# All five engines' step sequences laid anew, TensorE's filler steps taken out

**Trace summary.** One profiled execution on the slowest core, in us unless ns is written; L12 is line 12 of the kernel. 1 busy time (PEld: TensorE's weight loads), 2 busy tenths in 40 slices (PEclk: granted clock), 3 DMA queues, 4 the chain that ended last, 5 costly groups with the idle time before them and its releaser, 6 DMA issues. The chain is left out here.

```text
span 812.3 us, 12171 instructions
## 1 busy us (share of the span) xinstructions
PE 690.8 (85%) x4422; PEld 409.4 (50%) x4422; DVE 619.0 (76%) x1083; ACT 410.1 (50%) x832; POOL 391.0 (48%) x475
## 2 busy tenths in 40 slices
PE   6468878997999889989899989989889888978477
PEld 2234536555655555545654565555644565445124
DVE  1385295897779986888879976998699787984592
ACT  1223532962468363854378254844387237833542
POOL 6522140793239543773339623864367203910591
PEclk7568998998899999899999989999999999999799
DMA  5221400640026300650045201640055003200320
GB/s 137 66 115 37 137 1 9 196 170 8 1 55 216 117 1 6 201 172 11 2 123 193 72 1 30 203 143 8 2 181 183 18 9 122 91 8 1 135 74 14
DMA packets 41241, 66.40 MB, mean 82 GB/s; under 512 B 8041, under 2 KB 30398, under 8 KB 38846
## 3 DMA queue, kind: packets, MB, share of 16 engines
q1 hardware_dynamic: 39006, 64.58, 24.9%
q10 hardware_dynamic: 2176, 1.05, 0.5%
HBM read 57.68 MB, written 7.86 MB: 81 GB/s over the span
## 5 line engine op out<-in xcount | busy, mean ns | idle before, releaser
L586 POOL TENSOR_TENSOR shared<-u,bcrow 128x512 f32<-128x512 f32 x128 | 204.8, 1630 | 74.2 <-DVE u L952 36.9
L963 DVE TENSOR_TENSOR_SCAN shared<-ps_f,shared 128x512 f32<-128x512 f32 x128 | 151.1, 1209 | 8.5 <-ACT ps_f L733 4.4
L865 DVE TENSOR_REDUCE mx<-ps_s 128x2 f32<-128x512 f32 (+1 forms) x192 | 124.9, 685 | 38.6 <-PE ps_s L1005 36.8
L1005 PE MATMUL ps_s<-stack_mem 72*128 72x128 bf16 (+3 forms) x1024 | 140.6, 253 | 12.4 <-DVE mx L865 6.2
L1005 PE MATMUL ps_y<-shared,ident 128*128 128x512 f32 (+1 forms) x288 | 124.8, 564 | 19.4 <-DVE shared L972 17.7
L733 ACT ACTIVATE ps_f<-delta,amat 128x255 f32<-128x255 f32 x256 | 111.3, 477 | 34.1 <-DVE shared L963 33.6
L1005 PEld LDWEIGHTS ps_s<-stack_mem 74*128 74x128 bf16 (+1 forms) x1024 | 81.2, 100 | 69.2 <-DVE mx L865 15.9
L670 ACT ACTIVATE probs<-ps_s 128x512 f32<-128x512 f32 x192 | 104.2, 598 | 18.2 <-PE ps_s L1005 18.1
L1005 PE MATMUL ps_y<-zero_bf 128*128 128x512 bf16 x419 | 109.7, 388 | 2.0 <-DVE zero_bf L806 1.1
L551 POOL TENSOR_TENSOR rstd<-mv,cst 128x2 f32<-128x2 f32 x32 | 8.4, 262 | 170.5 <-DVE mv L786 170.5
L1005 PEld LDWEIGHTS ps_y<-shared,ident 128*128 128x128 f32 x288 | 50.5, 191 | 62.1 <-issue 30.2
(11 more groups left out here) (213 smaller groups left out, 1044.0 us busy)
## 6 DMA issues: line engine op xcount, KB each, us to landing
bcrow<-bc_dram SPq DMA_DIRECT2D x64, 512.0 KB, 4.2
stack_mem<-stack_dram SPq DMA_DIRECT2D x96, 192.0 KB
stack_dram<-parts SPq DMA_DIRECT2D x24, 256.0 KB, 5.9
x_tm<-in_L_attn_x_dram ACTq DMA_DIRECT2D x8, 128.0 KB, 3.4
xb<-in_L_attn_x_dram SPq DMA_DIRECT2D x8, 128.0 KB, 2.1
out_dram<-y_out SPq DMA_DIRECT2D x8, 128.0 KB, 2.2
fmem<-in_L_attn_conv_w_dram SPq DMA_DIRECT2D x1, 512.0 KB
lmem<-in_L_ffn_W_dram SPq DMA_DIRECT2D x2, 256.0 KB
```

The source lines that it names most:

```text
L586: G.tensor_tensor(bx[:, j % 2, c], u[:, c].unsqueeze(1).to_broadcast([P, 2, T]), bcrow[:, j % RING, 0], ALU.mult).then_inc(bx_sb, 1)
L865: V.tensor_reduce(mx[:, a, min(i, 1), hd[0]:hd[-1] + 1:2], ps_s[:, n % 2].rearrange("p (h n) -> p h n", h=len(hd)), AX.X, ALU.max).then_in ...
L963: V.tensor_tensor_scan(hs[:, j % HB, c].rearrange("p n t -> p (n t)"), ps_f[:, c, :], bx[:, j % 2, c].rearrange("p n t -> p (n t)"), 0.0, ...
L1005: return nc.tensor.matmul(o, lhsT, rhs, start=start, stop=stop, **kw)
```

**Old kernel.**

| | before |
|---|---|
| median time of 3 runs | 819.67 us (811.2 to 821.59) |
| span of the profiled execution | 812.3 us |
| TensorE matmul busy | 690.8 us (85%), 4422 matmuls |
| of it matmuls of zeros | 419 matmuls, 109.7 us |
| VectorE busy | 619.0 us (76%) |
| ScalarE busy | 410.1 us (50%) |
| GpSimd busy | 391.0 us (48%) |
| mean granted clock of TensorE | 0.943 |

**Task.**

```
x = layernorm(x + attention(x))      # softmax(q k^T) v and softmax(lines J lines^T) v_geo, gated
x = layernorm(x + fp4_ffn(x))        # silu(xq @ gate) * (xq @ up), rounded again, @ down
x = layernorm(x + mamba(x))          # conv, silu, h_t = a_t * h_(t-1) + b_t over 256 steps, 16 states
x = layernorm(x + lora_ffn(x))       # gelu(x @ (W1 + s*m1)^T + b1) @ (W2 + s*m2)^T + b2
```

**Patch.** The five strings are replaced. Each has as many letters of each block as before, in another order, except TensorE's, from which all 203 letters w are gone (990 letters become 787). The ten opening matmuls of zeros and those inside the first preparation stay. No step itself is changed.

```diff
--- before.py
+++ after.py
@@ -38,43 +38,41 @@
 
 ORDER = {
     "sp": """
-        ppppppccpccpcppppcccrrprcpcrrpprrrrpplcccrrcrpprrcpprrrrppllcrcpcrprcrrppcrrrrppllcccrrpcrprrpcp
-        rrrrppllcrccrprpccrrpprrrrppllcrpcrrcrrpcppcrrrrppllcccrrrrrccrrrrllrrrrrrrrrlll
+        pppppppcccccpppppccpcrrrcrrcprrrpprplpcccrrrrppcrcrlrprprpplccpcprrrrrcpcrrrrpplpplpcccrrrrccrrr
+        pprrppllcccrrrrrccrrrppprpppllppcccrrrcrcrrpprrrpllpcccrrrrcrcrrrrllrrrrrrrlrrll
     """,
     "pool": """
-        xppcppppppccnpppffpuuuuuuuuuuuuuuucumcnoppllffcppuuuuuuuuuuuuuuuumncopplplffpuuuuucuuuuuuuuuucum
-        nopplffppuuuuuuuuuuuuuuumulcncoppllpffpmuuuuuuuuuuuuuuuuccnoppllffmppuuuuuuuuuuuucuuuunoclffuuuu
-        umuuuuuuuuuuuclnolffuuuuuuuuuuuuuuuumloll
+        xppppcppppccnppffpmpcuuuuuuuuuuuuuuuucnoplpplffpmcuuuuuuuuuuuuuuuucnolppplffpuuuuuuuuuuuuuucuumc
+        nolppffpplmuuuuuuuuuuuuuuuuccnolppffpmclpuuuuuuuuuuuuuuuucnoplpffppcmluuuuuuuuuuuuuuuucnolffcuuu
+        uuuuuuuuuuuumunollfflmuuuuuuuuuuuuuuuuoll
     """,
     "act": """
...
     """,
     "dve": """
-        ppxxpxxxxxxpccccccccccccccccccccccccccNnccnncffcfffpccccpfffffccfccfmcccccccmcccccccmmssssssssss
-        sssssssssssNsnsssccnoocncfocfcfffpccllpfffffxcclccfcfcmcccccmcccccccmmssssssssssssssssssssNssnss
-        slnocnoccfccfcofffpccpllfffffcclfccfcmcccccclmcccccccmmssssssssssssssssssssssNnnsssnfoffffoccocc
-        ccplplfffffcclfccfccmcccccccmcccccccmmssssssssssssssssssssNssnlsssnocconfoccffffplpcclccffffflcc
-        fccfmcccccccmcccccccmmsssssssssssssssssssssNsnsssnnoccolofccccfpfffccpllfffffcclfccfcmccccccmccc
-        cccclmmssssssssssssssssssssssNsssnonccnfofccofffccllccfffffcclccfccfmcccccccmcccccmmssssssssssss
-        sssssssssNsnsssnonfffffolofllffffffmlmmmssssssssssssssssssssssssslooollll
+        ppxxpxxxpccccccccccccccccccccccccccxNxxnnccnfffffcccccpfffffpcccfccfmcccccccmccccmccmcssssssssss
+        sssssssNsssnssnssnsfffoffoccoccccplplfffffcclccfccfcmclcccccmccccccmmcsssssssssssssssssNsssssnss
+        snonffffofcoccccclcplpfffffcclcfccfmccclccccmccccccmmcssssssssssssssssssNssnssnssnsffofffococccc
+        llfffffplpccfccfmcccccccmcccmccccccmcssssssssssssssxNssssssssnssslnocconffofffccclcclpfffffplccf
+        ccfcmcccccccmccccccmmcsssssssssssssssssNsssnsssnsnsfffoffcoccclcocflcclpffffccplfccfcmcccccccmcc
+        ccclmmcsssssssssssNsssssssssssnsssnocconffoffflcccclfffffcclccfccfmcccccccmccccccmmcssssssssssss
+        sssssssNsnsssnsnsfffoffoolflflfffffmllmmmsssssssssssssssssssssssssooollll
     """,
     "pe": """
-        pppppppxppppppxxccwwccccwccccccwcccccccpccccccccccccccccccccccccccccwccccccwcNccccnpccnnpcpwwpcp
-        pccwwffccffwwwwwwwwwwwpwfccfwccwcccmmmccmccmccmmccwccccccccccccccccccsccwwccccsccsccccsNccccswww
-        wcsnsnpccnpsspopccpwwclcccplfflffcclwwwwwwlpwwlfcwcfwcccwwwwwwwmccmmmccmccmccmccwccccccccccccccc
-        cccccccssccccccssNccccscsnswnnsspccowccpcpcpccwwpwplwflfwwlfflwwwlcpclfwwwfccwwwwwcccmcmmcmccmcc
-        mcccmcccccccccccccccccsccccsccccsccccNsccccscssnpwwnpnwppsspccwwowffpclcwcclfflwwlccwwlplfccwfww
-        ccwwwwwwccmcmmccmccmccmccmccwwcccwcccccccccccccsccccsccccsccccwsNccccscspnsnpnsspccowpccppwwwlwl
-        ccfflccffwwlwwwwcplcwlfwfwccwwwcccmwmmccmccmccmwccmccwccccccccccccccccsccccsccccccccNssccccsscnp
-        snnccwsspoppccwwplcclwwwccwpwwfflfflpwwwccwwlwwlfwfwccwcccwmcmcmmccmccmccmccwccccccccccccccccccc
-        cccssccwNsccsccscccccssnssnnccowwwwwccwclwcwflflccfflwwlwwcclfccfwcccwwwwwwmccmmccmccmccmmwccccc
-        cccccccccccccwccccccsNsccsccccssccccscsnnnsswwwwwwoffffllwwwwllwwwwlwwwfwwflwwwmmmmwmmwmsswsswws
-        swwwsssowwwwwlwwwwlllllwwwwwww
+        pppppppppppppccccccccxccccxcccccccxpccccccccccccccccccccccccccccccccccccccNcnnncccpppfccfccffppp
+        ccfcfcccccpmmccmmccmccmmccccccccccccccccccsccccccsccsccccNccccccscpsnsnpnpspsspccopffcclcclffcll
+        lplcfccfccccmccmcmmccmccmmcccccccccccccccsccccccccscccNccccsccccscccsnpssnpnsscpopppfccfclcclcff
+        lcclllpfcfcccccmmccmmccmccmccmcccccccccccccccccsccccccsNcccccsscccccccsnsnpnpssspopcfcpfclcclflf
+        lllpfccfcccpmccmmcccmccmmccccmcccccccccccccccccccccscccsscNcccccccccsscccsnspnsnsccpopppccllfccf
+        clffplcllcffccpccmccmmccmccmccmmccccccccccccccccccsccccccccNscccsccccsccccnsnnssssppccofcfcpccff
+        lplccplpccllflfcccpcmccmccmmccmccmccmccccccccccccccccccccccssNccsccccsccccccssnsnsnsccolcclffccl
+        ffcclllfccfcccccmmccmmccmccmmcccccccccccccccccscccccccsccccccssccccscNccnnnssssofflffllllfflmmmm
+        mmmsssssssssollllll
     """,
 }
 
```

More of the change, by code:

```diff
@@ L46 @@
-        nopplffppuuuuuuuuuuuuuuumulcncoppllpffpmuuuuuuuuuuuuuuuuccnoppllffmppuuuuuuuuuuuucuuuunoclffuuuu
-        umuuuuuuuuuuuclnolffuuuuuuuuuuuuuuuumloll
+        xppppcppppccnppffpmpcuuuuuuuuuuuuuuuucnoplpplffpmcuuuuuuuuuuuuuuuucnolppplffpuuuuuuuuuuuuuucuumc
+        nolppffpplmuuuuuuuuuuuuuuuuccnolppffpmclpuuuuuuuuuuuuuuuucnoplpffppcmluuuuuuuuuuuuuuuucnolffcuuu
+        uuuuuuuuuuuumunollfflmuuuuuuuuuuuuuuuuoll
     """,
     "act": """
-        ppppppppppppppxpcxpxpccccpccccccccccccccccccccccpnpppppfpfpfcmmmmpmmccccscccsccsccsscsccccsscccs
@@ L51 @@
[L51 to L55, removed]
+        ppppppppppppppppxcxxppccccccccccccccccccccccccccnpppffppcppfmpmpmmmmsscccccscccscsscccccccssccss
@@ L56 @@
+        ccccscscccsspssnpppppffclplpfmmpmmmmssccccccccsssccsccscscccscccsscccscccsscsspnpppppflfplpfcmmm
+        pmmmcssccccccsccssscccccscsccsccsssccccccscsssnppppflflpppfpcmmpmmmmssccccsccscccccsscscccscsscc
+        cccsccssscccssnppppplcfflppfmpmmpmmmsscccccsccsccccsscccccsscscsccccssscccscssnpfpcfplpppplfpmmm
+        pmmmssccccccsccccsscccscccssscsccccssccccssscsnlcfflfmmmmmmsscccccccsscscscccccccssccsscccsscccs
+        sccssnffllfmmmmmmssssssssssssssssll
     """,
     "dve": """
-        ppxxpxxxxxxpccccccccccccccccccccccccccNnccnncffcfffpccccpfffffccfccfmcccccccmcccccccmmssssssssss
```

**Predicted.** No engine was taken as full by its own work; much of TensorE's work is a chain with VectorE, each waiting for the other. 819.7 - 8 (zeros removed) + 12 (clock in sequences) + 8 (tail) = 832 us, range 798 to 868.

**Effect.** Run time went up by 1.2%.

The changed kernel takes 826.78 us (median of 4 runs, 825.54 to 830.52) against 819.23 us before (median of 4, 811.2 to 821.59). The ratio is 1.0118, 95% interval 1.0065 to 1.0171: slower by more than the measurement is uncertain, by less than 2%. The profiled execution has a span of 825.1 us, 12.9 us over the 812.3 us of before, more than the 7.5 us between the medians. So single profiles are read here for where time goes, and medians and ratios for how much. A few executions of a kernel took over 1.5% longer than its fastest one; the medians count them, the ratios don't. A ratio is not the quotient of the two medians shown, and the kernel before, run again beside the experiments, had medians of 814.37, 814.51 and 817.16 us, so runs of different experiments are compared here by their ratios to it.

The account below looks back on a forecast made before the run.

Parts of the forecast that it names:

- The clock falls more often: In the sequences, without zeros: about one more 10 us stretch at 1.2 GHz for each sequence.
- What that costs: In each sequence's added slow stretch, some 1.5 of 4.8 us reach the path: 8 times 1.5 is 12 us.
- 8 us that the zeros give back: On TensorE, removed zeros mostly filled idle time; real steps get back 1 us a sequence, 8 us in all.
- The tail: At the kernel's end, a bare chain with about 10 us of short matmuls: 1.2 GHz adds some 8 us.
- The new orders, counted as neither better nor worse: Across the kernel, the new step orders were given no gain or loss and called the widest unknown.
- The route named for the other side: Attention's output earlier in the scan saves 3 us a sequence of VectorE idle, clock unchanged: near 795 us; faster 0.20.
- That zeros and orders add up: Over the whole kernel, removed zeros and new orders were separate terms of one sum, the orders adding nothing.

Follow-up runs that it names:

- run 19: No label but part of "run 19 times": the unchanged kernel before, executed 19 times beside three of the experiments, 811.39 to 827.61 us.

**Why the prediction was right, and which of its terms were not.**

The prediction said 832 us, 798 to 868; measured were 826.78 us and a ratio of 1.0118 (1.0065 to 1.0171). The time and the direction came out. Of its three outcomes it held slower by over 2% for the likeliest (0.44), and what came was the middle one, within 2% (0.36). That the total came out is luck: two large errors cancelled, a cost of the clock about 25 us too small and a gain of the new orders of about 28 us that was put at nothing.

The main cause of the outcome: without the zeros TensorE's clock is at 1.2 GHz for far longer, and in the old orders that costs 4.6% (856.51 us with the zeros taken out alone, ratio 1.0458, about 295 us at 1.2 GHz instead of 93 us); the new orders of the steps give 3.4 points of it back (1.0118, 267 us at 1.2 GHz), and 1.2% are left. The same end is reached the other way round: the new orders with all zeros kept took 827.38 us (1.0117), and taking the zeros out of them then cost nothing. So neither change has a price of its own; what is shown is the price of each beside the other.

- **The clock falls more often.** Predicted was about one more stretch of 10 us at half clock for each sequence, 80 us in all. With the zeros taken out alone the mean clock went from 0.943 to 0.828, which is 2 x 0.172 x 858.6 = 295 us at 1.2 GHz, 203 us more. The direction held, the amount was two and a half times the guess.
- **What that costs.** Predicted were 12 us for the sequences and 8 us for the tail, less 8 us that the zeros give back: 12 us net. Measured were some 37 us (4.58% by the ratio; by the medians of that experiment, 856.51 and 814.37 us, 42 us). This is the mis-sized term. Of the 46 us between the two profiles 32 lie in the seven stretches with feed-forwards and Mamba's projections, where TensorE and VectorE wait for each other in turn, 4.6 us a sequence instead of 1.5 us less 1 us. With zeros kept at both ends and removed between, the old orders still took 849.34 us, so it is the middle that pays. The 8 us that real steps get back were never measured in the old orders; in the new ones, 154 steps of zeros fewer in the middle gave 9 us (827.38 to 818.32 us).
- **The tail.** Predicted were 8 us; it grew from 19.4 to 24.3 us. Its four groups of matmuls on the chain (ps_f, ps_n, ps_v, ps_s) went from 1.98 + 1.08 + 0.88 + 2.07 = 6.01 us to 3.78 + 2.00 + 1.72 + 3.80 = 11.30 us. The mechanism was right, and 10 us of matmuls were too many: those that aren't zeros were busy for 7.1 us of the tail before (14.48 less 7.39 us) and for 13.1 us after. Even this size isn't firm, as the same instructions of the new orders' tail, without zeros, took 22.5 us in another profile.
- **The new orders, counted as neither better nor worse.** This step failed. They are worth 1.0458 - 1.0118 = 3.4% or 28 us without zeros. The route named for the other side, attention's output brought earlier into the scan, is what they do; what was not seen is that its gain is needed to pay for the clock. With all zeros kept, the same orders are worth nothing and cost 1.2% (827.38 us). With 22 steps of VectorE (the sum behind attention, its statistics, the first rounding steps) put back behind the gating of the ending sequence (the product of the scan's sums with silu(g)), the kernel took 846.11 us instead of 826.78 us. So 19 us hang on this early start: the steps ran in time in which VectorE otherwise waits for TensorE's last sums (16.9 us of such waits against 2.4 us). These are more steps than the 13 that the new orders had moved ahead of it, so the 19 us are no share of the 28.
- **That zeros and orders add up** was taken for granted by treating them as separate terms. They don't: the same 203 steps of zeros are worth 37 us in the old orders and nothing in the new ones (827.38 us with all of them back, ratio 1.0117), and 49 of them, at both ends alone, bring the new orders to 818.32 us, a ratio of 1.0016 (0.9973 to 1.0058).

The Trainium skill, "TensorE: Matmul & The Clock Gate", section "Terms", puts the penalty of a throttled clock at the throttled time times (1 - K/N), a half here. By it, as an estimate, the 203 us more at 1.2 GHz would cost 101 us. For TensorE's own work the trace agrees: with the zeros taken out alone the matmuls that aren't zeros took 678.4 us instead of 581.1 us, 97 us more. The kernel's time grew by 37 us only; there the measurement decides. Two of VectorE's waits for TensorE in the feed-forwards grew by 15 us in sum (18.6 to 34.0 us).

Open is why the scans take 360 us in the new orders with any zeros, against 347 us before. VectorE's moved steps alone don't explain it, as 360.8 us stayed with them moved back. GpSimd's products for the scan waited for their loaded rows for 27.0 us in the kernel before and for 58 to 65 us in the five profiles of the new orders, which fits; but they waited 56.4 us too in the old orders with zeros at both ends, whose scans took 353.7 us. Nor was it tried which of the zeros in the middle cost the new orders their 1%.

**What to carry to other kernels.**

What matmuls that only keep TensorE's clock up are worth depended here on the order of the work around them: 4.6% in one order and nothing in another. So price them together with the order, put them back part by part (ends, middle) rather than all or none, and look first for other engines' ready work to put where an engine waits for TensorE. The sign in these profiles was a low granted clock together with idle time on VectorE, which hands work to and fro with TensorE; from 200 to 300 us, where VectorE was busy for 85.33 us of 100, a clock of 0.88 instead of 0.95 took nothing from its work.

**What the runs showed that was not expected.**

- With all zeros back in the new orders TensorE has the same 4422 matmuls as before, but the mean clock was 0.915 and not 0.943; the tail stayed at 0.84 where it was at 1.00, with the same steps of zeros behind the same real steps.
- At 1.2 GHz a whole kernel lost far less than its matmuls lengthened: with the old orders 203 us more at half clock, matmuls 97 us longer in sum, the kernel 37 us. Within the new orders the time at half clock was about 141 us with all zeros (2 x 0.085 x 826.7) and 267 us without them, for the same time.
- Four kernels with the new orders and zeros in different places (none, all, the tail, both ends) had medians from 818.3 to 827.4 us, and the 10 runs of one and the same of them spread over 10 to 18 us, where the four runs of after spread over 5 us. The kernel before, run 19 times beside three of the experiments, spread over 16 us (811.39 to 827.61), so this is no mark of the new orders.
